# Attention times values with the values stationary, in four column groups of the array

**Trace summary.** How to read it: one execution, slowest core, us unless ns; L and a number is a source line. 1 busy time by engine, 2 the same in 40 slices (tenths; PEclk the granted TensorE clock), 3 DMA queues, 4 the chain that set the end, 5 groups by cost and what they waited for, 6 DMA issues and landing times.

```text
span 1420.3 us, 25439 instructions
## 1 busy us (share of the span) xinstructions
PE 1200.0 (84%) x6796; PEld 995.7 (70%) x6797; DVE 531.1 (37%) x1848; ACT 584.4 (41%) x1584; POOL 429.4 (30%) x538
## 2 busy tenths in 40 slices
PE   4999999997299999993899999999558888888840
PEld 3777787775188888882687877787447777777740
DVE  1247766766322222220346666676620000000003
ACT  1456555652044444441777777776211111111110
POOL 1015555545300000005646777752400000000026
PEclk9789999997599999996899999997569999999985
DMA  5253333332545444443423333321044444444444
GB/s 206 78 183 121 108 113 119 117 109 72 186 136 153 155 155 155 150 153 92 130 86 84 107 111 99 93 82 53 22 150 149 148 148 150 153 154 148 148 134 139
DMA packets 119664, 179.25 MB, mean 126 GB/s; under 512 B 16192, under 2 KB 84800, under 8 KB 119232
## 3 DMA queue, kind: packets, MB, share of 16 engines
q1 hardware_dynamic: 101376, 134.11, 30.0%
q0 software_dynamic: 15360, 41.96, 9.4%
q10 hardware_dynamic: 2880, 2.62, 0.6%
HBM read 121.36 MB, written 57.28 MB: 126 GB/s over the span
## 4 chain that ended last, share of the span: by engine, by line
PE 75%; POOL 7%; issue 6%; ACT 5%; DMA 3%; SPq 2%; DVE 1%; POOLq 1%; ACTq 1%; DVEq 0%
PE ps L934 31%; PE ps L1142 9%; PE ps L977 9%; PE ps L965 7%; PE ps L928 7%; PE ps L1059 5%; PE ps L1116 4%; PE ps L985 4%; POOL lists L400 2%; POOL arena L413 2%; ACT arena L570 2%; POOL gat L407 1%; ACT attnT L489 1%; SPq L255 1%; ACT probs L489 1%
## 5 line engine op out<-in xcount | busy, mean ns | idle before, releaser
L934 PE MATMUL ps<-attnT,arena 128*128 128x128 f32 x1184 | 149.4, 280 | 45.7 <-ACT attnT L489 44.0
L934 PEld LDWEIGHTS ps<-attnT,arena 128*128 128x128 f32 x1184 | 143.2, 195 | 61.2 <-issue 58.1
L391 POOL TENSOR_TENSOR ypos<-yrow,zeros 128x8 uint32<-128x8 uint32 (+1 forms) x17 | 3.7, 217 | 601.0 <-DMA ys<-qT 333.0
L621 ACT ACTIVATE probsT<-ps 128x512 f32<-128x512 f32 x74 | 44.2, 597 | 266.7 <-PE ps L1142 260.8
L489 ACT ACTIVATE probsT<-ps 128x512 f32<-128x512 f32 x200 | 120.3, 601 | 76.0 <-PE ps L985 38.5
L965 PEld LDWEIGHTS ps<-vv,probsT 128*128 128x128 f32 x1024 | 133.3, 202 | 21.3 <-issue 20.2
L934 PE MATMUL ps<-arena,gat 128*128 x584 | 141.5, 386 | 0.0
L965 PE MATMUL ps<-vv,probsT 128*128 128x17 f32 x1024 | 136.3, 269 | 0.1
L1142 PE MATMUL ps<-arena,probsT 128*128 x576 | 136.2, 379 | 0.0
L901 DVE COPY qT<-ps 128x256 f32<-128x256 f32 x36 | 15.3, 425 | 309.9 <-PE ps L1142 309.9
L934 PEld LDWEIGHTS ps<-arena,gat 128*128 128x128 f32 x584 | 106.2, 192 | 12.3
(11 more groups left out here) (206 smaller groups left out, 2099.2 us busy)
## 6 DMA issues: line engine op xcount, KB each, us to landing
arena<-in_w SPq DMA_DIRECT2D x152, 256.0 KB, 2.8
gat<-lists SPq DMA_DIRECT2D x191, 128.0 KB, 2.1
ys<-probsT SPq DMA_DIRECT2D x72, 256.0 KB, 2.2
arena<-in_we SPq DMA_DIRECT2D x16, 768.0 KB, 4.4
arena<-in_w SPq DMA_DIRECT2D x16, 512.0 KB
ys<-zeros SPq DMA_DIRECT2D x39, 128.0 KB, 2.2
ys<-qT SPq DMA_DIRECT2D x36, 128.0 KB, 2.4
ctxk<-in_ctx SPq DMA_DIRECT2D x32, 128.0 KB, 2.1
```

The costliest lines, as they stand in the source:

```text
L934: mm = pe.matmul(dst, lhs(c), rhs(c), start=c == 0, stop=c == KC - 1)
```

**Timings so far.**

- time, median of 3 runs: 1417.64 us (1417.12 to 1431.0)
- the profiled execution: 1422.03 us, span 1420.3 us
- PE busy: 1200.0 us, 84% of the span
- PEld / DVE / ACT / POOL busy: 995.7 / 531.1 / 584.4 / 429.4 us
- mean granted TensorE clock: 0.897 of full speed
- 200 to 282 us (layer 0 attention): PE / DVE / ACT / POOL busy: 82.0 / 58.1 / 47.5 / 48.2 us
- 800 to 900 us (layer 1 attention): PE / DVE / ACT / POOL busy: 98.8 / 66.9 / 73.6 / 70.7 us

**Computes.**

```python
# x, ctx: [16, 128, 256]
q, k, v = split_heads(ln(x) @ wq.T + bq), split_heads(ctx @ wk.T + bk), split_heads(ctx @ wv.T + bv)
scores = einsum('bhsd,bhtd->bhst', q, k) / 4        # layer 1: masked with -1e9
attn = softmax(scores, axis=-1)
y = einsum('bhst,bhtd->bhsd', attn, v)
x = x + merge_heads(y) @ wo.T + bo
x = x + experts(ln(x))                              # layer 0: 8 of 32 + shared, layer 1: 2 of 8
```

**Patch.** The values of a head become the weights, padded from 17 to 32 columns (16 values, one of ones, 15 of zeros), and the turned probabilities are streamed. Head n of a group writes partitions 32n to 32n+31 of AV, in the 128 columns of its group, so the result is turned. ScalarE copies all of AV to `heads`, TensorE transposes it back into AV in four transposes, ahead of the next scores, and VectorE divides as before, in two products for the new order of heads.

```diff
-VW = DK + 1
+VW = 2 * DK
...
+        heads = [behind(NG * P), arena[:, NT * TOP1 * D + KC * I1:][:, 0:NG * P]]
...
-            pool.memset(vv[:, :, DK:VW], 1.0).then_inc(sem("consts"), 1)
+            pool.memset(vv[:, :, DK + 1:VW], 0.0)
+            pool.memset(vv[:, :, DK:DK + 1], 1.0).then_inc(sem("consts"), 1)
...
+                        if g == 0 and on[-2]:
+                            act.wait_ge(sem(f"av_mm{l}"), (i - 1) * NG)
+                            copy(heads[l], AV[:]).then_inc(sem(f"heads{l}"), 1)
                         if on[-1]:
                             probs_back(i - 1, g)
...
-                        dve.wait_ge(sem(f"av_mm{l}"), (i - 1) * NG)
+                        dve.wait_ge(sem(f"headsT{l}"), i - 1)
                         wait(dve, f"aT_mm{l}", i - 2)
-                        av = AV[:, 0:H * VW].rearrange("p (h d) -> p h d", d=VW)
-                        link(dve.reciprocal(rden[:].unsqueeze(2), av[:, :, DK:VW]))
-                        mul(attn[:], av[:, :, 0:DK], rden[:].unsqueeze(2).to_broadcast([P, H, DK])).then_inc(sem(f"attn{l}"), 1)
+                        av = AV[:].rearrange("p (g n d) -> p g n d", n=HG, d=VW)
+                        link(dve.reciprocal(rden[:].rearrange("p (g n) -> p g n", n=HG).unsqueeze(3), av[:, :, :, DK:DK + 1]))
+                        for b in range(2):
+                            o = attn[:, b * (H // 2):(b + 1) * (H // 2), :].rearrange("p (g n) d -> p g n d", n=2)
+                            r = rden[:].rearrange("p (g n) -> p g n", n=HG)[:, :, 2 * b:2 * b + 2]
+                            ins = mul(o, av[:, :, 2 * b:2 * b + 2, 0:DK], r.unsqueeze(3).to_broadcast([P, NG, 2, DK]))
+                        ins.then_inc(sem(f"attn{l}"), 1)
...
-                            mm = pe.matmul(AV[:, hd * VW:(hd + 1) * VW], probsT[:, g % 2, n, :], vv[:, hd, :], start=True, stop=True)
+                            mm = pe.matmul(AV[n * VW:(n + 1) * VW, g * P:(g + 1) * P], vv[:, hd, :], probsT[:, g % 2, n, :], start=True, stop=True)
                         mm.then_inc(sem(f"av_mm{l}"), 1)
+
+                    def turn_heads():
+                        pe.wait_ge(sem(f"heads{l}"), i - 1)
+                        turn(AV, heads[l]).then_inc(sem(f"headsT{l}"), 1)
...
                     for g in range(NG):
                         if on[-1]:
                             turn_probs(g)
+                        if g == 0 and on[-2]:
+                            turn_heads()
```

More of the change, by code:

```diff
@@ L110, in build @@
         arena = sb("arena", [P, max(E0 * XW0, E1 * (KC * I1 + FC * D))])
-        at = iter(np.cumsum([E0 * XW0, 4 * KC * D, KC * 4 * P, KC * D, KC * E0, 2 * KC * P, 2 * TAB0, D, KC * P, KC * 2 * P]))
+        at = iter(np.cumsum([E0 * XW0, 4 * KC * D, KC * 4 * P, KC * D, KC * E0, 2 * KC * P, 2 * TAB0, D, KC * P, KC * 2 * P, NG * P]))
         def behind(n):
@@ L133, in build @@
         oneb = sb("oneb", [P, P], BF16)
-        ones = sb("ones", [P, P])
+        ones = sb("ones", [E0, P])
         zeros = sb("zeros", [P, D])
```

**Forecast.** The prediction took TensorE to bound each step of the two attention layers, with little slack on VectorE. Layer 0 adds 6 us and layer 1 adds 22 us: 1417.6 + 28 = 1446 us, range 1400 to 1485.

**Outcome.** Slower: a run takes 6.6% more time than it did.

The changed kernel takes 1516.26 us (median; 1514.6 to 1517.74) against 1418.8 us (1417.12 to 1431.0) for the kernel before: ratio 1.0656, 95% interval 1.0596 to 1.0716. The profiled execution has a span of 1515.8 us, and the mean granted TensorE clock fell from 0.897 to 0.854 of full speed.

What follows compares the result with a forecast made beforehand.

Steps and rivals of the forecast that it cites:

- The direction: Whole kernel: slower, 1446 us from 1417.6; chance of slower by over 1% 0.56.
- the place of the wait: End of each attention step: ScalarE's copy of AV must end before TensorE's transposes start, and the next scores queue behind.
- the transposes: Attention steps, TensorE: four more transposes, 0.57 us per step.
- the saving: Product with the values: column groups overlap partly, an estimated 0.55 us per group in place of 0.85, 1.2 us less per step.
- The wait in layer 0: ScalarE free only at 174.0, copy lasts 0.6, TensorE ready at 173.2: 1.4 us of waiting per step.
- the earlier middle part: Layer 0: the step grows by 0.8 us and its earlier middle part gives half back, 16 x 0.4 = 6 us.
- The way to the other side: Four column groups fully side by side, 0.25 us per group, ScalarE and VectorE move up, copy no longer stalls TensorE: 1390 us.

**Why the prediction was wrong.**

The direction and the place of the wait were right: the kernel became slower, and because TensorE waits for a copy that stands behind other work in ScalarE's order. The forecast was 1446 us (1400 to 1485); measured were 1516 us.

**The main cause.** At every tile TensorE stands still until ScalarE has copied the product out of PSUM, 77.0 us over the run, and after most of these waits it works at half its clock, for some 3 us in one step looked at and 13 us in another. With the wait kept as long but filled with matmuls on constants the kernel took 1432.05 us, 84 us less, although TensorE had more to do: the mean granted clock rose from 0.854 to 0.924, and the ratio to the kernel before fell from 1.066 to 1.003. With the copy moved ahead of ScalarE's exponentials and diagonals, and nothing else changed, it took 1405.59 us, 0.984 of the kernel before on the same chip.

**The step that failed: a wait was priced as idle time alone.** The prediction added up the wait, the transposes and the saving at the speed of the rows before. It had no term for the clock. Time at half the clock is twice the missing share of the mean clock: 2 x 0.103 x 1420.3 = 293 us before and 2 x 0.146 x 1515.8 = 443 us after. The 150 us more are worth at most half of that, 75 us, where TensorE sets the pace. With it the account closes: +77 of waiting, +19 for the transposes (0.59 us in each of 32 steps), -69 for the product (below), +75 for the clock give +102; measured +97. This is an account and not a proof, since half of the slow time is an upper bound. That the clock was most of the loss is shown by the filled wait, which kept the stretch ahead of the transposes as long (2.75 us a step, 2.56 without the filling). Its 84 us hold more than that loss, since it also had less time at half the clock than the kernel before (218 us against 293). Without the column groups, with the product as before and the same copy, wait and transposes (another output), the clock was 0.845, though the waits came to 45.9 us only: how much a wait costs in clock does not follow from its length alone, and by what it goes was not settled.

The Trainium skill, "TensorE: Matmul & The Clock Gate", section "HAM oscillation — how this bites in real kernels", describes a loop whose wait in every iteration lets the clock fall, so that each iteration starts at the slow level. The traces here agree: scores took 2.01 us after a wait of 2.69 us, at a granted clock of 0.50, and 1.06 us after the filled one, at 1.00.

**The product was sized too dear.** The prediction took 0.55 us for a group of four heads, two records of a head in turn and neighbours beside them. It is 0.36 us for a group that stands alone (0.89 before, medians by starts) and 0.575 us for two in a row (1.70 before). With 90 groups alone and 19 pairs that is 90 x 0.53 + 19 x 1.13 = 69 us less, in place of 38. The Trainium skill, "TensorEngine Tiling (Array Packing)", section "Key Properties", says that different tiles can load and multiply in parallel. Eight records of 128 streamed columns in 0.285 us of such a pair bear it out: one after another, at the 0.14 us of a transpose's record of 128 columns, they would take 1.1 us. This error pointed the other way, towards faster.

**The wait in layer 0 was sized too small, and nothing was given back.** The prediction had 1.4 us of waiting per step in layer 0 and 2.4 in layer 1; measured were 38.6 / 16 = 2.4 and 38.4 / 16 = 2.4. In layer 0 the faster product brings TensorE to the wait earlier, while ScalarE still waits for VectorE's maxima, so the product's saving went into the wait. The prediction let the earlier middle part return half of the loss. Instead the steps of layer 0 grew from 16.9 to 21.0 us (starts of ScalarE's tanh, once a step: 101.8 to 355.0 us before, 94.9 to 409.4 us after, 15 steps).

**The way to the other side was named rightly.** The prediction gave 1390 us, 28 less than before, if the column groups ran side by side and the copy did not stall. They do, and without the stall it is 1405.59 us, 22 less than the kernel before on that chip, though it took a move of the copy and did not come of itself. What made the change slower was the place of its copy in one engine's order. There the saving of 69 us of TensorE's time no longer comes out in full: the attention of layer 0 became 18.5 us shorter and that of layer 1 4 us longer. With the column groups and no copy or transposes at all (another output) the kernel took 1410.53 us in one run, and TensorE waited 23.3 us for VectorE's routing, against 8.3 before.

**What to carry to other kernels.**

Before adding a round trip through another engine, find what stands ahead of it in that engine's program and when that is done: the copy lasts 0.6 us, its place in the order cost 2.4 us of waiting a step, and the clock behind it, and decided between 1.07 and 0.98 of the time. Price a new wait of TensorE by the rows behind it too: if it recurs in each step, compare the duration of the same instruction before and after the wait, since a fallen clock can cost as much as the wait (here up to 75 us beside 77). To tell idle time from clock, fill the wait with work that nobody needs and time it.

**What the runs showed that was not expected.**

- More work made the kernel faster: 10 records per step that nothing reads took it from 1516 to 1432 us (1.066 to 1.003 of the kernel before), and its mean clock of 0.924 is above that of the kernel before (0.897).
- Off the path the copy and the transposes cost nothing that shows: 1405.59 us with them, the copy moved ahead, and 1410.53 us (one run, another output) without them, on the same chip.
- Four heads side by side in column groups of 32, in f32 and on all 128 rows, went from 0.85 to 0.285 us per group where two groups follow each other, three times as fast, and from 0.89 to 0.36 us where one stands alone, 2.5 times. A load has 32 columns of weights in place of 128 (109 ns in place of 192 ns, medians).
